# Per-batch hand-over from cross attention to causal attention, with the causal stage's weight plan moved up one step

## The chip, the cores and the metric

The program runs on all 8 cores of one Trainium2 chip; each core works on 2 of the 16 batches and there is no exchange between cores. The metric is the device time of the slowest core, in microseconds (us).

## What is computed

Two layers on x (16 batches, 128 tokens, 256 channels) with a context of the same shape. Each line adds to x:

```python
x = x + gamma * attention_8_heads(layernorm(x), ctx, ctx)   # stage a
x = x + moe_16_experts_top4(layernorm(x))                   # stage b
x = x + cross_attention_fp8(layernorm(x), ctx)              # stage c
h0 = layernorm(x)                                           # stage d: causal attention
h  = h0 + causal_attention(rmsnorm(h0, norm1_w))            # 16 heads, 4 key/value heads, rotary
x  = x + h + moe_8_experts_top2(rmsnorm(h, norm2_w))        # stage e
```

The change lies between stage c and stage d, and in the plan of weight transfers of stage d.

## The kernel before

The kernel is written engine by engine: each stage appends its instructions to the five engines, and semaphores order them across engines. A stage's inner loop is `ticks`: a list of (lag, function) pairs, in which function f of step u is issued at tick u + lag. The order within a tick is the order of that list, on each engine. Cross attention (stage c) has 16 steps: 8 groups of heads times 2 batches. Causal attention (stage d) has 8: 4 groups times 2 batches, step u working on group u // 2 and batch u % 2. Its names begin with `da_`, those of cross attention with `ca_`.

**Weights.** All weights stream through 16 slots in SBUF as numbered chunks: 36 to 43 belong to stage d (even ones `in_d_w`, 128x1536; odd ones `in_d_wo`, 128x1024) and 44 to 59 to stage e (`in_e_w`, 128x1536). Each chunk passes three operations: a DMA on POOL's queue that brings it in as bf16 (`load`, L195, tile `w_upper`); on ScalarE its negative (`negate`, L211, `w_lower`); and a second DMA that adds the float32 original onto that negative, so that `w_lower` becomes the rounding remainder (`lower`, L220). A load of chunk n waits until chunk n - 16 is used and chunk n - 4 is negated; a lower waits for its negation. Three tables, `LOADS`, `LOWERS` and `NEGATES`, say at which step of a stage POOL and ScalarE issue each of these; step -1 is ahead of the stage's first step. POOL runs `planned` (L228) after its two rotary additions of a step, ScalarE runs `negate_planned` between the evacuation of the transposed probabilities and the exponentials of the score step before (`exps`, L1537).

**Hand-over.** At the end of stage c VectorE waits for the last output projection, adds the 512 columns of both batches onto x (L1694), and `double_norm` takes both batches' statistics (L1042 to L1051), POOL their inverse roots (L1031), VectorE both normalised batches (L1019, tile `m_norm`), TensorE four transposes (L1073), ScalarE the scaling by channel (L1232), VectorE the split into two bf16 parts (L1240, L1242), then both batches of h0 (`first_norm`). After this come the first projections of stage d (L1421), which need all three of Q, K and V weights and, for the key half, both batches' parts. TensorE runs matmuls on a tile of zeros (`still`, L104, `keep_clock`) where it would idle.

The lines of `ticks` stages that the prediction's steps follow:

```python
stages = [(3, concat), (0, value), (1, evac_qk), (2, evac_prob), (0, negate), (1, exps)]      # ScalarE
stages = [(2, reciprocal), (2, scaled), (3, second_part), (0, rotary_q), (0, rotary_k), (1, minimum)]  # VectorE
stages = [(0, rotate(0)), (0, rotate(1)), (0, fetch)]                                          # POOL
stages = [(0, project_q), (0, project_kv), (1, turn_qk), (2, turn_prob), (3, out_proj), (1, scores),
          (2, weighted)]                                                                       # TensorE
```

Each `scores` step of stage d opens with one matmul of the mask (L1446), so that these rows count the steps. `turn_prob` (L1458) transposes the probabilities.

Of the kernel before, what the change touches and what calls it, by code (L numbers as in the profile page):

```python
# [17 lines left out]
P = 128  # L18
# [116 lines left out]
class Weights:  # L135
# [17 lines left out]
        "d": {-1: [43, 44], 0: [45, 46], 1: [47], 2: [48, 49], 3: [50], 4: [51], 5: [52], 6: [53], 7: [54]},  # L153
# [4 lines left out]
        "d": {-1: [39, 40], 0: [41, 42], 1: [43], 2: [44, 45], 3: [46], 4: [47], 5: [48], 6: [49], 7: [50]},  # L158
        "e": {-1: [51, 52], **{u: [53 + u] for u in range(7)}},
# [3 lines left out]
        "d": {0: [41, 42], 1: [43, 44], 2: [45], 3: [46, 47], 4: [48], 5: [49], 6: [50], 7: [51]},  # L163
# [1047 lines left out]

class CausalTokens:


    def __init__(self, k: Kernel, w: Weights, scope, norms, src_ok):
        io, block = k.io, k.block
# [20 lines left out]
        def _(dve):  # L1237
            for g in range(B):
# [5 lines left out]
            first_norm(dve)  # L1244
# [16 lines left out]
def attention(k: Kernel, w: Weights, form, t, scope, target, heads=None):  # L1261
# [110 lines left out]
    def _(pe):  # L1372
        if cross:
            pe.wait_ge(heads.out, heads.FILLS)
        else:
            pe.wait_ge(consts, CONSTS)
# [64 lines left out]
        def scores(u):  # L1441
# [139 lines left out]
    def _(dve):  # L1581
# [109 lines left out]
        dve.wait_ge(*summed(STEPS - 1))  # L1691
        sums_ = F.rearrange("p (b d) -> p b d", b=B)
        if cross:
            dve.scalar_tensor_tensor(out=target[:], in0=sums_, scalar=k.cross.proj[:, 0:1], in1=target[:],  # L1694
                                     op0=ALU.mult, op1=ALU.add).then_inc(acc_ok, 1)
# [5 lines left out]
def program(nc, io, out):  # L1701
    with ExitStack() as ctx:
# [6 lines left out]
        with ExitStack() as scope:  # L1709
            x_ok, last_batch = layer0_attention(k, w, scope)  # L1710
# [80 lines left out]
```

## Time and profile before

| | |
|---|---|
| median of 3 runs | 391.81 us (391.8 to 392.99) |
| the profiled execution | 393.67 us |
| its span on the slowest core (core 7) | 391.9 us |
| spans of the 8 cores | 384.4 to 391.9 us |
| granted TensorE clock, mean by core | 0.974 (core 7) to 0.996 (core 6) |
| TensorE busy on core 7 | 358.0 us, 91% of the span |

The span runs from the first to the last instruction of a core. Rows are read as start in us from that core's first instruction, length, engine, line, operation, tiles written and read, and in brackets the idle time ahead of it and what ended that. In the stretch 226 to 325 us core 7 runs the tail of cross attention, the hand-over at 248 to 255, and causal attention to 318.

### The profile page before, as it was taken

To read this page: it belongs to the slowest core of one execution; us is meant where nothing else is said; L and a number is where in the kernel's file an instruction comes from. 1 tells how busy PE (TensorE), PEld (TensorE's weight loads), DVE (VectorE), ACT (ScalarE), POOL (GpSimd) and SP (SyncE) were. 2 spreads that over 40 slices of the span, in tenths; PEclk is the share of its full clock that TensorE was granted. 3 is DMA by queue.
4 is the path that set the end of the run, shared out by engine and by line. 5 is a ranking of instruction groups with operands and counts; after the bars stand their busy time and mean duration, and the time that the engine had idled before them with its cause. 6 is when DMAs were issued, how large, how long until landed. Compare 5 with 4: busy or idle time off the path is not lost.

```text
span 391.9 us, 8041 instructions; the slowest of 8 cores (384.4 to 391.9 us)
## 1 busy us (share of the span) xinstructions
PE 358.0 (91%) x2814; PEld 284.1 (73%) x2814; DVE 276.5 (71%) x855; ACT 247.6 (63%) x556; POOL 149.6 (38%) x199
## 2 busy tenths in 40 slices
PE   8999899999999878799999978776999879999996
PEld 3688478888874457688888866354766648888885
DVE  5866478999986867799999999655457444444444
ACT  1767067475556859989999983175778636653231
POOL 4343204224144154666565554274364231320000
PEclk9999799999999989999999999999799998999999
DMA  5999998999999996988675961739999953998000
GB/s 98 126 156 153 154 143 114 158 156 154 155 157 148 154 128 77 128 97 115 83 100 87 132 85 14 122 42 164 159 162 124 148 70 78 143 149 114 2 0 28
DMA packets 20808, 44.82 MB, mean 114 GB/s; under 512 B 4240, under 2 KB 5280, under 8 KB 20768
## 3 DMA queue, kind: packets, MB, share of 16 engines
q0 software_dynamic: 17280, 43.00, 77.9%
q1 hardware_dynamic: 3344, 1.04, 1.5%
q8 instruction: 23, 0.38, 0.4%
q10 hardware_dynamic: 144, 0.26, 0.2%
q14 instruction: 17, 0.14, 0.1%
HBM read 87.02 MB, written 0.26 MB: 223 GB/s over the span
## 4 chain that ended last, share of the span: by engine, by line
PE 38%; DVE 21%; issue 18%; POOL 12%; DMA 6%; ACT 4%; DVEq 0%; POOLq 0%; ACTq 0%
PE ps L716 15%; PE ps L753 5%; POOL ca_rstd L1353 5%; DVE ca_nq L1617 4%; DMA w_upper<-in_b_w 4%; DVE ca_stats L1591 3%; PE ps L104 3%; POOL w_upper L195 3%; PE ps L1421 3%; PE ps L1484 3%; POOL w_lower L220 3%; DMA w_upper<-in_e_w 2%; PE ps L1449 2%; DVE ca_y L1656 2%; DVE ca_mv L1601 1%
## 5 line engine op out<-in xcount | busy, mean ns | idle before, releaser
L716 PE MATMUL ps<-m_XT,w_upper 128*128 128x256 bf16 x512 | 87.1, 276 | 0.4 <-DVE m_XT L816 0.2
L211 ACT ACTIVATE w_lower<-w_upper 128x1536 bf16<-128x1536 bf16 (+2 forms) x52 | 70.2, 1356 | 3.8 <-DMA w_upper<-in_e_w 3.8
L716 PE MATMUL ps<-m_XT,w_lower 128*128 128x256 bf16 x256 | 70.5, 275 | 0.0
L716 PEld LDWEIGHTS ps<-m_XT,w_upper 128*128 128x128 bf16 x512 | 50.5, 99 | 7.4 <-DVE m_XT L816 1.0
L753 PE MATMUL ps<-w_upper,m_hT 128*128 128x256 bf16 x256 | 43.6, 273 | 0.8 <-DVE x L911 0.6
L1421 PE MATMUL ps<-w_upper,ct_xs 128*128 128x256 bf16 (+1 forms) x256 | 34.2, 249 | 1.1 <-DVE ct_xs L1199 1.1
L753 PE MATMUL ps<-w_lower,m_hT 128*128 128x256 bf16 x128 | 34.9, 273 | 0.0
L676 ACT ACTIVATE m_hT<-m_hid 128x512 bf16<-128x512 f32 x32 | 20.0, 626 | 22.2 <-DVE m_hid L877 15.3
L220 POOL DMA_DIRECT2D w_lower<-in_b_w x16 | 14.0, 872 | 47.1 <-ACT w_lower L211 31.8
L104 PE MATMUL ps<-still 128*128 128x512 bf16 x98 | 29.6, 444 | 1.2 <-DVE still L99 1.2
L890 DVE TENSOR_TENSOR m_hT<-m_hid,m_hT 128x512 bf16<-128x512 f32 x32 | 22.0, 687 | 11.9 <-ACT m_hT L676 11.9
L1334 POOL TENSOR_TENSOR ca_prob<-ca_prob,ca_rsum 128x512 f32<-128x512 f32 x16 | 16.9, 1058 | 33.3 <-DVE ca_rsum L1649 33.3
L1548 ACT ACTIVATE ca_qk<-ps,cs_hw 128x256 f32<-128x256 f32 (+1 forms) x64 | 27.8, 540 | 2.6 <-PE ps L1436 2.6
L1421 PE MATMUL ps<-w_lower,ct_xs 128*128 128x256 bf16 (+1 forms) x128 | 28.6, 248 | 0.0
L220 POOL DMA_DIRECT2D w_lower<-in_e_w x16 | 14.2, 890 | 36.8 <-ACT w_lower L211 36.8
L753 PEld LDWEIGHTS ps<-w_upper,m_hT 128*128 128x128 bf16 x256 | 24.9, 98 | 4.7 <-DVE m_hT L890 1.6
L716 PEld LDWEIGHTS ps<-m_XT,w_lower 128*128 128x128 bf16 x256 | 25.3, 99 | 3.2
L1353 POOL TENSOR_TENSOR ca_rstd<-ca_var,half 128x6 f32<-128x6 f32 x16 | 22.0, 1377 | 14.2 <-DVE ca_var L1609 14.2
L885 DVE TENSOR_TENSOR m_hid<-ps,m_sig 128x512 f32<-128x512 f32 x16 | 11.1, 692 | 23.0 <-ACT m_sig L668 22.9
L1421 PEld LDWEIGHTS ps<-w_upper,ct_xs 128*128 128x128 bf16 x256 | 23.0, 99 | 5.1 <-DVE ct_xs L1199 1.7
L1537 ACT ACTIVATE ca_prob<-ps,ca_nmax 128x128 f32<-128x128 f32 x64 | 22.8, 380 | 5.6 <-DVE ca_nmax L1642 5.3
L668 ACT ACTIVATE m_sig<-ps 128x512 f32<-128x512 f32 x16 | 9.6, 597 | 24.2 <-PE ps L716 23.9
(244 smaller groups left out, 912.2 us busy)
## 6 DMA issues: line engine op xcount, KB each, us to landing
w_upper<-in_b_w POOLq DMA_DIRECT2D x16, 384.0 KB, 13.0
w_lower<-in_b_w POOLq DMA_DIRECT2D x16, 384.0 KB, 12.2
w_upper<-in_e_w POOLq DMA_DIRECT2D x16, 384.0 KB, 10.0
w_lower<-in_e_w POOLq DMA_DIRECT2D x16, 384.0 KB, 10.4
w_upper<-in_c_w POOLq DMA_DIRECT2D x16, 320.0 KB, 8.5
w_lower<-in_c_w POOLq DMA_DIRECT2D x16, 320.0 KB, 6.0
w_upper<-in_d_w POOLq DMA_DIRECT2D x4, 384.0 KB, 7.4
w_lower<-in_d_w POOLq DMA_DIRECT2D x4, 384.0 KB, 7.0
```

What stands on the lines that cost most here:

```text
L104: pe.matmul(self.ps[:, bank, :], self.still[:, 0:P], self.still[:], start=True, stop=True)
L211: act.activation(self.parts[1][:, s, cols], self.parts[0][:, s, cols], ACT.Copy, scale=-1.0).then_inc(self.negated, 1)
L220: pool.dma_start(self.parts[1][:, s, cols], self.chunks[n], accum_op=ALU.add).then_inc(self.lower_in[r], 16)
L676: act.activation(hT[:, s, 0].rearrange("p f t -> p (f t)"), hid[:, s, :], ACT.Copy).then_inc(h_hi, 1)
L716: mm = pe.matmul(GU[:, 2 * (u % 2) + half, blocks(f)], w.part(a, FIRST + u, at, at + P), XT[:, b, ch, :], start=(ch == 0 and (a, b) == PRO ...
L753: mm = pe.matmul(OUT[:, e % 2 * B + t, 0:D], hT[:, u % 2, b, f, t * P:(t + 1) * P], w.part(a, FIRST + u, at, at + D), start=(part == 0 and ...
L890: dve.tensor_tensor(hT[:, s, 1].rearrange("p f t -> p (f t)"), hid[:, s, :], hT[:, s, 0].rearrange("p f t -> p (f t)"), ALU.subtract).then ...
L1334: eng.tensor_tensor(prob[:, p], prob[:, p], rsum[:, p, :, None].to_broadcast([P, 4, P]), ALU.mult).then_inc(p_ok, 1)
L1353: pool.tensor_tensor(rstd[:, p, :], var[:, p, :], k.half[:, 0:NH], ALU.pow).then_inc(rstd_ok, 1)
L1421: mm = pe.matmul(QKV[:, bank, lo * P:hi * P], tokens(which, xpart, ch, b), weights, start=(ch == 0 and (wpart, xpart) == PRODUCTS[0]), sto ...
L1537: ins = act.activation(prob[:, p, h, :], S[:, h * P:(h + 1) * P], ACT.Exp, bias=nmax[:, p, h:h + 1], scale=-1.0, accum_out=sums[:, p, h:h ...
L1548: ins = act.activation(qk[:, p, a:b, :].rearrange("p h d -> p (h d)"), TQ[:, a // 4, a % 4 * P:(a % 4 + b - a) * P], ACT.Identity, bias=hw ...
```

## The change

Three edits.

Of the tables, the causal stage gets a new entry, "drain", between steps -1 and 0: POOL issues it behind the two inverse roots of the hand-over, ScalarE ahead of its first work in stage d. What stood at step 0 moves there and most of the rest moves up by one step.

The hand-over is taken apart by batch (`BatchNorms`, a rewritten `CausalTokens`). VectorE adds the first batch's 256 columns among the last rounding instructions of cross attention (`added(0)`), takes that batch's statistics while TensorE does the last output projection, then adds the second batch and goes on by batch. The fillers on TensorE go from 14 and 3 to 2, 2 and 2.

TensorE's wait for the causal mask and the bf16 identity (`consts`, made by POOL) moves from the start of stage d to its first `scores`. POOL makes these now behind the "drain" transfers.

```diff
     LOADS = {
-        "d": {-1: [43, 44], 0: [45, 46], 1: [47], 2: [48, 49], 3: [50], 4: [51], 5: [52], 6: [53], 7: [54]},
+        "d": {-1: [43, 44], "drain": [45, 46], 0: [47, 48], 1: [49], 2: [50], 3: [51], 5: [52], 6: [53], 7: [54]},
...
     NEGATES = {
-        "d": {0: [41, 42], 1: [43, 44], 2: [45], 3: [46, 47], 4: [48], 5: [49], 6: [50], 7: [51]},
+        "d": {"drain": [41, 42], 0: [43, 44], 1: [45], 2: [46], 3: [47], 4: [48], 5: [49], 6: [50], 7: [51]},
...
+class BatchNorms:
...
+    def statistics(self, dve, g):
+
+        dve.bn_stats(self.stats[:, g, :], self.k.x[:, g, :]).then_inc(self.chain, 1)
+        dve.wait_ge(self.chain, 2 * g + 1)
+        dve.bn_aggr(self.mv[:, g, :], self.stats[:, g, :]).then_inc(self.chain, 1)
+        dve.wait_ge(self.chain, 2 * g + 2)
+        dve.tensor_scalar(self.var[:, g, 0:1], self.mv[:, g, 1:2], 1.0 + EPS, EPS * EPS, ALU.mult, ALU.add)
+        dve.tensor_scalar(self.var[:, g, 1:2], self.mv[:, g, 1:2], EPS, None, ALU.add).then_inc(self.var_ok, 1)
...
 class CausalTokens:
...
+        @block.gpsimd
+        def _(pool):
+            w.planned(pool, "d", -1)
+            for g in range(B):
+                norms.root(pool, g)
+            w.planned(pool, "d", "drain")
+
+        @block.tensor
+        def _(pe):
+            k.keep_clock(pe, 2)
+            for g in range(B):
+                pe.wait_ge(norm_ok, g + 1)
+                for c in range(DC):
+                    mm = pe.transpose(TP[:, g, c * P:(c + 1) * P], second[:, g, c * P:(c + 1) * P], ident[:])
+                mm.then_inc(turned, 1)
+                k.keep_clock(pe, 2)
 
         @block.scalar
         def _(act):
+            w.negate_planned(act, "d", "drain")
...
-            first_norm(dve)
+            norms.norm(dve, 0, 0, second).then_inc(norm_ok, 1)
+            dve.wait_ge(*src_ok)
+            norms.statistics(dve, 1)
+            split(0)
+            norms.norm(dve, 0, 1, second).then_inc(norm_ok, 1)
+            split(1)
+            for g in range(B):
+                ins = norms.norm(dve, 1, g, first)
...
-        else:
-            pe.wait_ge(consts, CONSTS)
...
             if not cross:
+                if u == 0:
+                    pe.wait_ge(consts, CONSTS)
...
+        def added(b):
+            dve.wait_ge(*summed(STEPS - B + b))
+            dve.scalar_tensor_tensor(out=target[:, b, :], in0=F[:, b * D:(b + 1) * D], scalar=k.cross.proj[:, 0:1],
+                                     in1=target[:, b, :], op0=ALU.mult, op1=ALU.add).then_inc(acc_ok, 1)
+
         def rounds(step):
 
             def f(u):
+                if step == 2 and u == STEPS - 1:
+                    added(0)
...
         if cross:
...
+            dve.wait_ge(acc_ok, 1)
+            norms.statistics(dve, 0)
+            added(1)
```

Where instructions stand: on ScalarE, from the last evacuation of cross attention (`ca_probT`) to the first exponentials of causal attention (`da_prob`); before:

```order
L1561 ACTIVATE ca_probT<-ps 128x512
L1226 UNCONDITIONAL_BRANCH
L1232 ACTIVATE dt_finT<-ps,s_d_chan 128x128 x4
L1505 UNCONDITIONAL_BRANCH
L1515 ACTIVATE da_v<-ps 128x128
L211 ACTIVATE w_lower<-w_upper 128x1024
L211 ACTIVATE w_lower<-w_upper 128x1536
L1515 ACTIVATE da_v<-ps 128x128
L1552 ACTIVATE da_qk<-ps 128x512
L1554 ACTIVATE da_qk<-ps 128x128
L211 ACTIVATE w_lower<-w_upper 128x1024
L211 ACTIVATE w_lower<-w_upper 128x1536
```

The same place on ScalarE now:

```order
L1621 ACTIVATE ca_probT<-ps 128x512
L1274 UNCONDITIONAL_BRANCH
L212 ACTIVATE w_lower<-w_upper 128x1024
L212 ACTIVATE w_lower<-w_upper 128x1536
L1281 ACTIVATE dt_finT<-ps,s_d_chan 128x128 x4
L1565 UNCONDITIONAL_BRANCH
L1575 ACTIVATE da_v<-ps 128x128
L212 ACTIVATE w_lower<-w_upper 128x1024
L212 ACTIVATE w_lower<-w_upper 128x1536
L1575 ACTIVATE da_v<-ps 128x128
L1612 ACTIVATE da_qk<-ps 128x512
L1614 ACTIVATE da_qk<-ps 128x128
```

The negations of chunks 41 and 42 moved ahead of `dt_finT`, those of 43 and 44 from step 1 to step 0; in step 1, ahead of the first `da_prob`, now stands the negation of chunk 45 alone.

On POOL, from the transfers of step -1 to the first rotary additions (`da_nq`) and step 0's transfers; before:

```order
L195 DMA w_upper<-in_e_w 128x1536
L1031 TENSOR_TENSOR dn_rstd<-dn_var,half 128x2 x2
L1339 UNCONDITIONAL_BRANCH
L1342 CAST da_identb<-ident 128x128
L1343 MEMSET da_mask 128x512
L1345 AFFINE_SELECT da_mask<-da_mask 128x512
L1361 TENSOR_TENSOR da_nq<-da_ra,da_rb 128x512
L1361 TENSOR_TENSOR da_nq<-da_ra,da_rb 128x128
L220 DMA w_lower<-in_d_wo 128x1024
L220 DMA w_lower<-in_d_w 128x1536
L195 DMA w_upper<-in_e_w 128x1536 x2
```

The same place on POOL now:

```order
L196 DMA w_upper<-in_e_w 128x1536
L1236 TENSOR_TENSOR dn_rstd<-dn_var,half 128x2 x2
L221 DMA w_lower<-in_d_wo 128x1024
L221 DMA w_lower<-in_d_w 128x1536
L196 DMA w_upper<-in_e_w 128x1536 x2
L1397 UNCONDITIONAL_BRANCH
L1400 CAST da_identb<-ident 128x128
L1401 MEMSET da_mask 128x512
L1403 AFFINE_SELECT da_mask<-da_mask 128x512
L1419 TENSOR_TENSOR da_nq<-da_ra,da_rb 128x512
L1419 TENSOR_TENSOR da_nq<-da_ra,da_rb 128x128
```

Four transfers (lowers of 41 and 42, loads of 45 and 46) moved ahead of the mask and of step 0's additions; behind these additions now follow the lowers of 43 and 44 and the loads of 47 and 48.

On VectorE, from the last rounding of cross attention to the first rotary product (`da_ra`); before:

```order
L1089 TENSOR_SCALAR ca_big<-ca_big 128x512
L1090 TENSOR_TENSOR ca_y<-ca_y,ca_big 128x512
L1091 TENSOR_TENSOR ca_cat<-ca_y,ca_big 128x512
L1694 SCALAR_TENSOR_TENSOR x<-ps,cs_proj,x 128x512
L1038 UNCONDITIONAL_BRANCH
L1042 BN_STATS dn_stats<-x 128x6 x2
L1046 BN_AGGR dn_mv<-dn_stats 128x2 x2
L1049 TENSOR_SCALAR dn_var<-dn_mv 128x2
L1051 TENSOR_SCALAR dn_var<-dn_mv 128x2
L1019 TENSOR_SCALAR m_norm<-x,dn_mv,dn_rstd 128x256 x2
```

The same place on VectorE now:

```order
L1722 SCALAR_TENSOR_TENSOR x<-ps,cs_proj,x 128x256
L1090 TENSOR_SCALAR ca_big<-ca_big 128x512
L1091 TENSOR_TENSOR ca_y<-ca_y,ca_big 128x512
L1092 TENSOR_TENSOR ca_cat<-ca_y,ca_big 128x512
L1227 BN_STATS dn_stats<-x 128x6
L1229 BN_AGGR dn_mv<-dn_stats 128x2
L1231 TENSOR_SCALAR dn_var<-dn_mv 128x1
L1232 TENSOR_SCALAR dn_var<-dn_mv 128x1
L1722 SCALAR_TENSOR_TENSOR x<-ps,cs_proj,x 128x256
L1285 UNCONDITIONAL_BRANCH
L1240 TENSOR_SCALAR m_norm<-x,dn_mv,dn_rstd 128x256
L1227 BN_STATS dn_stats<-x 128x6
```

One addition of 512 columns became two of 256, the first of them ahead of three rounding instructions; the first batch's statistics stand ahead of the second addition, and the second batch's statistics behind the first batch's normalisation.

## Rows read from the trace of the kernel before

**Rows 1.** Cores view: span and mean granted TensorE clock.

```profile
core 7: 391.9 us, clock 0.974
```

**Rows 2.** Chain of waits, core 7, 225 to 292: start us, us, what.

```profile
259.62 9.68 DMA w_upper<-in_e_w
```

**Rows 3.** ScalarE in order of time, core 7, 251 to 270.

```profile
251.89 1.50 ACT L1232 ACTIVATE dt_finT<-ps,s_d_chan 128x128 f32<-128x128 f32 x4 [9.39 <-PE ps L1073]
...
260.21 2.43 ACT L211 ACTIVATE w_lower<-w_upper 128x1024 bf16<-128x1024 bf16 x2
262.53 0.37 ACT L1537 ACTIVATE da_prob<-ps,da_nmax 128x128 f32<-128x128 f32 x1
...
269.32 1.48 ACT L211 ACTIVATE w_lower<-w_upper 128x1536 bf16<-128x1536 bf16 x1 [3.01 <-DMA w_upper<-in_e_w]
```

**Rows 4.** VectorE in order of time, core 7, 245 to 268.

```profile
245.67 0.29 DVE L1089 TENSOR_SCALAR ca_big<-ca_big 128x512 f16<-128x512 bf16 x1
...
248.03 0.75 DVE L1694 SCALAR_TENSOR_TENSOR x<-ps,cs_proj,x 128x512 f32<-128x512 f32 x1 [1.14 <-PE ps L1484]
248.81 0.75 DVE L1042 BATCH_NORM_STATS2 dn_stats<-x 128x6 f32<-128x256 f32 x2
...
250.89 0.74 DVE L1019 TENSOR_SCALAR m_norm<-x,dn_mv,dn_rstd 128x256 f32<-128x256 f32 x2 [0.77 <-POOL dn_rstd L1031]
...
255.36 0.69 DVE L1630 TENSOR_TENSOR da_ra<-ps,s_d_cos 128x512 f32<-128x512 f32 x1 [0.40 <-PE ps L1421]
...
261.69 0.69 DVE L1642 TENSOR_REDUCE da_nmax<-ps 128x4 f32<-128x512 f32 x1 [1.52 <-PE ps L1449]
...
266.82 0.69 DVE L1642 TENSOR_REDUCE da_nmax<-ps 128x4 f32<-128x512 f32 x1
```

**Rows 5.** TensorE in order of time, core 7, 265 to 291.

```profile
265.02 0.66 PE L1458 MATMUL ps<-ident,da_prob 128*128 128x128 f32 x4 [0.87 <-DVE da_prob L1334]
265.52 0.38 PE L1446 MATMUL ps<-da_mask,da_identb 128*128 128x512 bf16 x1
...
273.20 1.11 PE L1458 MATMUL ps<-ident,da_prob 128*128 128x128 f32 x4 [3.05 <-DVE da_prob L1334]
...
276.66 0.63 PE L1446 MATMUL ps<-da_mask,da_identb 128*128 128x512 bf16 x1
...
284.19 0.38 PE L1446 MATMUL ps<-da_mask,da_identb 128*128 128x512 bf16 x1
...
288.72 0.66 PE L1458 MATMUL ps<-ident,da_prob 128*128 128x128 f32 x4
...
290.64 0.38 PE L1446 MATMUL ps<-da_mask,da_identb 128*128 128x512 bf16 x1
```

**Rows 6.** Windows of 1 us, core 7: busy by engine, PEclk, DMA share, GB/s.

```profile
252.00:253.00 1.00, 0.77 (x5) 0.15 (x2) 0.27 (x1) 1.00 (x4) 0.84 (x2) 1.00 0.08 12
...
273.00:274.00 1.00, 0.80 (x4) 0.81 (x5) 1.00 (x3) 0.52 (x2) 0.09 (x1) 0.50 1.11 203
```

**Rows 7.** POOL in order of time, core 7, 241 to 260.

```profile
241.10 0.91 POOL L220 DMA_DIRECT2D w_lower<-in_d_wo  x1
...
250.13 1.53 POOL L1031 TENSOR_TENSOR dn_rstd<-dn_var,half 128x2 f32<-128x2 f32 x2 [6.00 <-DVE dn_var L1051]
...
258.43 0.91 POOL L220 DMA_DIRECT2D w_lower<-in_d_wo  x1
```

**Rows 8.** POOL, ScalarE and TensorE of core 6, in order of time.

```profile
254.00 0.91 POOL L220 DMA_DIRECT2D w_lower<-in_d_wo  x1
264.81 1.48 ACT L211 ACTIVATE w_lower<-w_upper 128x1536 bf16<-128x1536 bf16 x1 [2.92 <-DMA w_upper<-in_e_w]
268.68 0.66 PE L1458 MATMUL ps<-ident,da_prob 128*128 128x128 f32 x4 [2.97 <-DVE da_prob L1334]
```

**Rows 9.** POOL and ScalarE of core 5, in order of time.

```profile
255.03 0.91 POOL L220 DMA_DIRECT2D w_lower<-in_d_wo  x1
267.60 1.48 ACT L211 ACTIVATE w_lower<-w_upper 128x1536 bf16<-128x1536 bf16 x1 [4.67 <-DMA w_upper<-in_e_w]
```

More of the change, by code:

```diff
@@ L157 @@
         "c": {**{u: [24 + u] for u in range(12)}, 13: [36], 14: [37], 15: [38]},
-        "d": {-1: [39, 40], 0: [41, 42], 1: [43], 2: [44, 45], 3: [46], 4: [47], 5: [48], 6: [49], 7: [50]},
-        "e": {-1: [51, 52], **{u: [53 + u] for u in range(7)}},
+        "d": {-1: [39, 40], "drain": [41, 42], 0: [43, 44], 1: [45], 2: [46], 3: [47], 4: [48], 5: [49], 6: [50],
+              7: [51]},
+        "e": {-1: [52], **{u: [53 + u] for u in range(7)}},
     }
@@ L1209, in _, with __init__, root, norm @@
             second_part(3)
+class BatchNorms:
+    def __init__(self, k: Kernel):
+        sb = lambda n, s: k.sb(k.ctx, f"dn_{n}", s)
+        self.k = k
+        self.stats = sb("stats", [P, B, 6])
+        self.mv = sb("mv", [P, B, 2])
+        self.var = sb("var", [P, B, 2])
+        self.rstd = sb("rstd", [P, B, 2])
+        self.chain, self.var_ok, self.rstd_ok = (k.sem(f"dn_{n}") for n in ("chain", "var_ok", "rstd_ok"))
+    def statistics(self, dve, g):
[5 more added lines that the diff above has]
+        dve.tensor_scalar(self.var[:, g, 1:2], self.mv[:, g, 1:2], EPS, None, ALU.add).then_inc(self.var_ok, 1)
+    def root(self, pool, g):
+        pool.wait_ge(self.var_ok, g + 1)
+        pool.tensor_tensor(self.rstd[:, g, :], self.var[:, g, :], self.k.half[:, 0:2], ALU.pow).then_inc(self.rstd_ok, 1)
+    def norm(self, dve, j, g, dst):
+        dve.wait_ge(self.rstd_ok, g + 1)
+        return dve.tensor_scalar(dst[:, g, :], self.k.x[:, g, :], self.mv[:, g, 0:1], self.rstd[:, g, j:j + 1],
+                                 ALU.subtract, ALU.mult)
 class CausalTokens:
-    def __init__(self, k: Kernel, w: Weights, scope, norms, src_ok):
-        io, block = k.io, k.block
+    def __init__(self, k: Kernel, w: Weights, scope, first, second, norms, src_ok):
+        io, block, ident = k.io, k.block, k.ident
         sb = lambda n, s, dt=F32: k.sb(scope, f"dt_{n}", s, dt)
@@ L1237, in _, with split @@
         def _(dve):
-            for g in range(B):
+            def split(g):
                 dve.wait_ge(fin_ok, g + 1)
@@ L1258, with attention @@
     tag, heads, vheads, groups = "d", 5, 1, 4
-def attention(k: Kernel, w: Weights, form, t, scope, target, heads=None):
+def attention(k: Kernel, w: Weights, form, t, scope, target, heads=None, norms=None):
     nc, io, ident, tag, block, ps = k.nc, k.io, k.ident, form.tag, k.block, k.ps
@@ L1476, in out_proj @@
             pe.wait_ge(cat_ok, u + 1)
+            if cross and u == STEPS - 1:
+                pe.wait_ge(acc_ok, 1)
             for j in range(4):
@@ L1690, in _ @@
         ticks(STEPS, stages, tail, EARLY)
[L1691 to L1692 removed]
         if cross:
[L1694 to L1698 removed]
+            dve.wait_ge(acc_ok, 1)
+            norms.statistics(dve, 0)
+            added(1)
+        else:
+            dve.wait_ge(*summed(STEPS - 1))
+            dve.tensor_tensor(target[:], F.rearrange("p (b d) -> p b d", b=B), target[:], ALU.add).then_inc(acc_ok, 1)
+    return acc_ok, B if cross else 1
 def program(nc, io, out):
@@ L1708, in program @@
         k.cross = CrossScales(k)
+        norms = BatchNorms(k)
         with ExitStack() as scope:
```

12 lines of the change are left out of this document (6 added, 6 removed).

## Prediction

> **What bounds the kernel now.** I read the cores view first, since the time is that of the slowest core: core 7 ends last [rows 1], and all times below are on its clock unless another core is named. Then the chain of waits through the place that the change touches. One link stands out: 9.68 us in which the chain lies on the transfer of one weight chunk for stage e [rows 2]. It is chunk 45, loaded behind step 0 of causal attention and due for negation on ScalarE in step 2. The list of ScalarE shows what this costs: it idles 3.01 us ahead of that negation [rows 3], and the exponentials of score step 1 stand behind it in its queue. They start only at the negation's end, near 270.7, while their minimum was ready at 267.5 (266.82 + 0.69) [rows 4]. TensorE then waits 3.05 us for the probabilities, and the matmuls after that run slowly: four transposes take 1.11 us where 0.66 is usual [rows 5], at a granted clock of 0.50 [rows 6], 1.2 instead of 2.4 GHz.
>
> So the causal stage has a hole, and I size it by the mask matmuls, one per score step. From step 1 to step 4 is 290.64 - 265.52 = 25.12 us; a settled step is 290.64 - 284.19 = 6.45 [rows 5]. Three such steps are 19.35. The hole is **5.6 us** (25.12 - 19.35 - 0.2; the 0.2 is the negation of a chunk, which even without a wait would end at 266.3 + 1.4 = 267.7, 0.2 behind the minimum). Of it the slow clock is 2.6: from the transposes to the next mask takes 3.46 instead of 1.92 (273.20 to 276.66, 288.72 to 290.64), and the interval after it 7.53 instead of 6.45 [rows 5].
>
> **The table edit.** It takes the hole away if the chunks arrive a step sooner. Each operation is only moved; the count of transfers and negations stays. Negations 41 and 42 go to the stretch in which ScalarE waits 9.39 us for the hand-over's transposes; they cost 2.4 there [rows 3] and are hidden. In step 0 those of 43 and 44 take the place of 41 and 42, the same sizes. In step 1 one of 1.48 replaces two of together 2.43 [rows 3].
>
> The question is chunk 45, which now has to be there in step 1 instead of 2. The nearest row for its way is the same set of four transfers in the same order (lower 41, lower 42, loads 45 and 46): issued from 258.43 on [rows 7], chunk 45 in at 269.32 [rows 3], 10.9 us. Cores 6 and 5 show 10.8 and 12.6 [rows 8, 9]. Now POOL issues this set behind the second inverse root, which I put at 250.9 below. The set ahead of it, issued from 241.10 on [rows 7], has ended soon after that: the DMA share is 0.08 in the microsecond from 252 on [rows 6]. So I take 10.9 again, the core that ends last: chunk 45 at 261.8, its negation done at 263.2. Before, the exponentials of step 0 began at 262.53 [rows 3]. **They begin 0.6 us later than now**, and all behind them with them. Bounds: no delay if the chunk comes 2 us sooner; 1.7 more with core 5's 12.6. Core 5 itself is 3.4 us ahead of core 7 here (255.03 against 258.43) [rows 7, 9], so its 1.7 doesn't make it the last.
>
> The Trainium skill gives such a load a shorter way: DMA: Bandwidth & Descriptors, section Anatomy of one DMA, has a fixed 2.0 us plus bytes over 436 GB/s for a transfer that POOL issues. For 384 KB that is, as an estimate, 2.9 us from issue; chunk 45 would be there well ahead of its need, and the sum would be that of rival A. The trace disagrees for a load that is third in a set of four: 9.68 us [rows 2].
>
> Later chunks: 46 comes behind 45 and is due a step later. 47 and 48 are issued behind step 0, where 45 and 46 are now, and due in steps 3 and 4. Past the arrival of 45 the queue has 46, the lowers of 43 and 44 and then 47 to move, 1,408 KB. The set from 241.10 moved 1,280 KB in under 11 us, its start included [rows 6, 7]: 117 KB per us at least; at most I take the 203 of [rows 6]. That is 7 to 12 us, 47 in at 269 to 274. ScalarE's turn for it is near 273 (266.3, where its idle time of [rows 3] begins, plus a step and the shift). I count nothing, and keep the miss for rival B.
>
> On POOL the set stands ahead of the identity, the mask and step 0's rotary additions. Four issues of 0.91 [rows 7] end by 254.5; three small operations, which I bound by the roots' 0.77 each, by 256.8. The first additions are wanted near 256. They may be late by 0.7; the cover is the wait for chunk 45, 1.5 us long (261.7 to 263.2, next part). The mask itself is first needed near 260.
>
> **The hand-over edit.** VectorE's addition of 512 columns takes 0.75, the two batches' statistics 0.75, the two normalisations 0.74 [rows 4]; by batch I take half, 0.4. The first addition goes in at 245.67, ahead of three rounding instructions, so cross attention's last output projection ends 0.4 later, at 248.4. Meanwhile VectorE takes the first batch's statistics, and POOL's root (half of 1.53 [rows 7]) ends at 248.8. Second addition to 248.85, first normalisation to 249.3, two transposes to 249.8, ScalarE's half of 1.50 [rows 3] to 250.7, split to 251.5. The second batch's statistics lie beside this, its root ends at 250.9: the start of the "drain" set.
> So the first batch is ready early, but its projection doesn't follow: TensorE has the second batch's transposes ahead of it in its order, and these wait for the normalisation that VectorE does behind the first split (251.9). VectorE in turn has the second split (to 254.0) and both batches of h0 (0.73) ahead of the first rotary product: 254.7 instead of 255.36 [rows 4]. **The edit is worth 0.65 us**, which reaches the minimum of step 0 (ready at 262.4 [rows 4], then 261.7). But the exponentials behind it wait for chunk 45 until 263.2, so in my sum it pays nothing beyond putting the set at 250.9.
>
> **Sum.** -5.6 from the hole, +0.6 from the later first exponentials: -5.0 on core 7, span 386.9 [rows 1]. The profiled execution goes from 393.67 to 388.7. It stands 1.86 above the median of the runs; with the same difference that gives 391.81 - 5.0 = **386.8 us**. What follows step 4 moves as a block.
>
> **Rivals.**
> A, chunk 45 in time. For it: the set meets a queue that has just been busy. Against: three cores show 10.8 to 12.6 us. The exponentials then start 0.7 sooner instead of 0.6 later: gain 5.6 + 0.7 = 6.3, 385.5.
>
> B, one more hole: chunk 47 misses, or TensorE's clock falls once more in step 1. TensorE waited 0.87 us for the first probabilities [rows 5], which grows by 0.6 to 1.3. Core 6 idled 2.97 us and its next transposes still took 0.66 [rows 8]; core 7 fell after 3.05 [rows 5]. So the wait would have to double. Price 2.6: 389.4. The other door to it is the fillers, 17 before and 6 now; TensorE's longest idle stretch in the new hand-over is from its fillers behind the first transposes (250.2) to 251.9, 1.7 us, short of both rows.
> The Trainium skill speaks against the change here: TensorE: Matmul & The Clock Gate, Part 1, calls the throttled state the default and activity what releases it, so fewer fillers risk the clock. By it the sum would be B's; the rows on 2.97 and 3.05 us put the fall beyond such a stretch.
>
> C, the hole only moves: with core 5's 12.6 us on core 7, the wait ahead of the first exponentials grows and the clock falls there: -5.6 + 0.6 + 1.7 + 2.6 = -0.7, 391.1. The edit would not do what it says.
>
> D, slower. Place: the negation of chunk 45 in step 1. If the set takes 16 us instead of 10.9, because its lowers and loads share the queue with the set before, the exponentials start 5.7 late and the clock falls: -5.6 + 5.7 + 2.6 = +2.7, 394.5. It decides from 13.3 us on (2.4 more than 10.9, with the 0.6 and the 2.6, eat the 5.6). For it: 12.6 on core 5 is not far. Against: no core reached it, and the queue empties just as the set starts [rows 6].
>
> **How the numbers follow.** Forecast 0.55, A 0.17, B 0.14, C 0.08, D 0.06. About 0.3% (1.2 us) is what a measurement of this kernel can tell from no change. Forecast, A and B are faster: 0.86; C the same: 0.08; D slower: 0.06. The range takes in A, the forecast and B, with half a microsecond at either end for the size of the terms: 385.0 to 390.0.
>
> **What would show it.** ScalarE's idle time ahead of the negation in step 1 about 2.2 us and ended by the DMA (it is free from 259.6), none ahead of that in step 2; mask matmuls about 6.5 us apart from step 1 on; granted clock 1.00 through the causal stage; the first rotary product 0.65 us sooner after the last rounding of cross attention. The prediction is wrong if that idle time is nil (A), if the clock falls or chunk 47 is waited for (B), or if a core that never had the hole becomes the last.

## The result, and the profile after

The changed kernel takes **388.62 us** in the median of five runs (lowest 387.92), the kernel before 391.97 beside it. In some executions the cores of one die run slower, whatever the kernel (two of these five, at 403 and 404 us), so the ratios are of the other executions, and the times below are taken over dies that did not. The median of the three others is 388.01, which is 3.96 us less than before; the ratio is 0.989 with a 95% interval of 0.986 to 0.992. The forecast was 386.8, a gain of 5.0. The direction and the range held, the gain is four fifths of the forecast one, and the forecast's ratio, 0.987, lies inside the interval. On a second chip the ratio is 0.988 (0.984 to 0.992).

The cores view of the profiled execution (388.01 us), against [rows 1]:

```profile
core 0: 382.6 us, clock 0.987
...
core 2: 381.6 us, clock 0.995
...
core 7: 385.7 us, clock 0.986
```

Core 7 ends last again, 6.2 us sooner. That flatters the change. A mark just ahead of it is the last smoothing of cross attention, VectorE's multiplication with which the last rounding starts. It began at 240.58, before at 244.29, so 3.7 us come from earlier stages, which the change does not touch. From there to the mask matmul of step 6 it is 57.5 us, before 58.3: only 0.8 is gained where the change lies, and 1.7 behind it. The mean over the eight cores falls from 388.6 to 383.8.

ScalarE on core 7, the rows that answer to [rows 3]:

```profile
253.05 2.42 ACT L212 ACTIVATE w_lower<-w_upper 128x1024 bf16<-128x1024 bf16 x2
...
260.98 1.48 ACT L212 ACTIVATE w_lower<-w_upper 128x1536 bf16<-128x1536 bf16 x1 [3.85 <-DMA w_upper<-in_e_w]
262.37 0.35 ACT L1597 ACTIVATE da_prob<-ps,da_nmax 128x128 f32<-128x128 f32 x1
...
266.05 1.48 ACT L212 ACTIVATE w_lower<-w_upper 128x1536 bf16<-128x1536 bf16 x1
```

The wait for chunk 45 has moved from step 2 to step 1 and stands ahead of the first exponentials. It is 3.85 us here, 0.9 to 2.3 on cores 1, 2, 3 and 6, nil on 0, 4 and 5. No later negation waits for a transfer on any core. The chain of waits has it as its longest link, where [rows 2] had 9.68:

```profile
248.17 12.79 DMA w_upper<-in_e_w
```

TensorE on core 7, against [rows 5]: the mask matmuls (L1504 now) and the first transposes:

```profile
257.19 0.39 PE L1504 MATMUL ps<-da_mask,da_identb 128*128 128x512 bf16 x1 [0.86 <-ACT da_qk L1614]
...
264.86 0.66 PE L1516 MATMUL ps<-ident,da_prob 128*128 128x128 f32 x4 [3.89 <-DVE da_prob L1392]
265.36 0.38 PE L1504 MATMUL ps<-da_mask,da_identb 128*128 128x512 bf16 x1
...
273.23 0.38 PE L1504 MATMUL ps<-da_mask,da_identb 128*128 128x512 bf16 x1
...
279.69 0.38 PE L1504 MATMUL ps<-da_mask,da_identb 128*128 128x512 bf16 x1
```

From step 2 on they stand 6.46 us apart. Step 1 to step 4 is 19.39 us on cores 0, 1 and 5 and 20.79 here, where the clock falls once more behind the 3.89 us of idling; it was 25.12. The hole is gone, and a smaller one stands a step ahead of it: step 0 to step 1 is 8.17 us (265.36 - 257.19), where 5.03 is usual.

The hand-over itself, in one-microsecond windows of core 7 and of core 2 (columns: busy share and count of PE, PEld, DVE, ACT, POOL; granted clock; DMA share; GB/s):

```profile
249.00:250.00 1.00, 1.00 (x4) 0.32 (x3) 0.59 (x2) 0.34 (x1) 1.00 (x5) 0.50 0.60 91
250.00:251.00 1.00, 1.00 (x3) 0.29 (x2) 1.00 (x3) 0.00 (x0) 1.00 (x3) 0.50 1.05 127
```

```profile
249.00:250.00 1.00, 1.00 (x7) 0.47 (x5) 0.12 (x1) 0.81 (x2) 1.00 (x4) 1.00 0.64 44
250.00:251.00 1.00, 1.00 (x7) 0.48 (x6) 0.97 (x3) 0.00 (x0) 1.00 (x4) 1.00 0.63 54
```

On core 7 TensorE runs the first projections at 1.2 GHz (0.50), on core 2 at 2.4. Such a fall between 248 and 259 us is on cores 0, 1, 4, 5 and 7; before, on none. It comes in two places. On cores 1 and 7 it follows the idle stretch ahead of the second batch's transposes (1.64 us), on cores 0, 4 and 5 a longer one ahead of step 1's projections (2.0 us, where the kernel before has 0.95). TensorE on core 7, then on core 0:

```profile
248.06 0.44 PE L1270 MATMUL ps<-ident,m_norm 128*128 128x128 f32 x2 [1.64 <-DVE m_norm L1240]
```

```profile
253.48 1.01 PE L1477 MATMUL ps<-w_upper,dt_nT 128*128 128x512 bf16 x2 [2.02 <-DVE da_rb L1693]
```

Cores 2, 3 and 6 have idle stretches of 1.64 and 1.90 us in these places and kept the full clock, so no run shows what tells the cores apart. The fall has a price: the first mask comes 15.9 us behind the last smoothing where the clock holds, 16.6 on cores 1 and 7, and 18.5 to 18.6 on 0, 4 and 5, whose clock had also fallen in the tail of cross attention (before, on cores 2 and 5, such a fall alone makes 17.0 of 16.1). POOL and VectorE at the same place on core 7, against [rows 4, 7]:

```profile
247.01 1.07 POOL L221 DMA_DIRECT2D w_lower<-in_d_wo  x1
247.63 1.38 POOL L221 DMA_DIRECT2D w_lower<-in_d_w  x1
248.17 1.94 POOL L196 DMA_DIRECT2D w_upper<-in_e_w  x2
249.26 1.16 POOL L1400 CAST da_identb<-ident 128x128 bf16<-128x128 f32 x1
249.50 1.53 POOL L1401 MEMSET da_mask<- 128x512 bf16 x1
```

```profile
250.07 1.11 DVE L1240 TENSOR_SCALAR h<-x,dn_mv,dn_rstd 128x256 f32<-128x256 f32 x2
252.18 0.69 DVE L1690 TENSOR_TENSOR da_ra<-ps,s_d_cos 128x512 f32<-128x512 f32 x1 [1.00 <-PE ps L1477]
```

The two batches of h0 take 1.11 us instead of 0.73, while POOL makes identity and mask beside them, and POOL's clearing of the mask takes 1.53. The set of four "drain" transfers is issued from 247.01 on; the negation of chunk 45 starts at 260.98, 13.97 us later. By its landing, chunk 45's way from the set's first issue is 13.95 us on core 7 and 10.5 to 11.7 on the seven others. Cores 0, 4 and 5 do not wait for it, but not because it comes sooner (10.5 to 11.0): the fallen clock has made ScalarE's turn for it later. Core 4, ScalarE, with no idle time ahead of the negation of chunk 45, which had landed at 257.8:

```profile
258.78 1.49 ACT L212 ACTIVATE w_lower<-w_upper 128x1536 bf16<-128x1536 bf16 x1
```

### The profile page after: what moved, and what is told of

Same layout as the page of the kernel before. It is cut to its first block, busy times and chain, and to the rows that moved or that the text cites. A ratio compares the mean times of both kernels' runs of the same rounds, so it can differ in the third digit from the quotient of the medians.

```text
span 385.7 us, 8024 instructions; the slowest of 8 cores (381.6 to 385.7 us)
## 1 busy us (share of the span) xinstructions
PE 351.5 (91%) x2803; PEld 280.3 (73%) x2803; DVE 277.0 (72%) x858; ACT 248.1 (64%) x556; POOL 150.7 (39%) x199
## 4 chain that ended last, share of the span: by engine, by line
PE 37%; DVE 20%; issue 16%; DMA 11%; POOL 10%; ACT 4%; DVEq 0%; POOLq 0%; ACTq 0%
PE ps L717 14%; PE ps L754 5%; POOL ca_rstd L1411 5%; DVE ca_nq L1677 4%; DMA w_lower<-in_b_w 4%; DMA w_upper<-in_b_w 4%; DVE ca_stats L1651 4%; DMA w_upper<-in_e_w 3%; PE ps L1477 3%; PE ps L1507 2%; PE ps L1544 2%; DVE ca_y L1716 2%; POOL w_lower L221 2%; PE ps L104 2%; POOL w_upper L196 2%
## 5 line engine op out<-in xcount | busy, mean ns | idle before, releaser
L717 PE MATMUL ps<-m_XT,w_upper 128*128 128x256 bf16 x512 | 85.5, 273 | 0.5 <-DVE m_XT L817 0.5
L677 ACT ACTIVATE m_hT<-m_hid 128x512 bf16<-128x512 f32 x32 | 20.1, 628 | 20.3 <-DVE m_hid L878 13.3
L104 PE MATMUL ps<-still 128*128 128x512 bf16 x87 | 25.3, 423 | 1.2 <-DVE still L99 1.2
```

Source lines behind the costliest of these rows:

```text
L104: pe.matmul(self.ps[:, bank, :], self.still[:, 0:P], self.still[:], start=True, stop=True)
L677: act.activation(hT[:, s, 0].rearrange("p f t -> p (f t)"), hid[:, s, :], ACT.Copy).then_inc(h_hi, 1)
L717: mm = pe.matmul(GU[:, 2 * (u % 2) + half, blocks(f)], w.part(a, FIRST + u, at, at + P), XT[:, b, ch, :], start=(ch == 0 and (a, b) == PRO ...
```

## Experiments

The kernels ran on three chips, four on each, with the kernel before beside them. A kernel's time is the mean span over the four cores of an undisturbed die, averaged over the timed runs, with two standard errors; a difference has 0.4 to 0.8. The *stretch* is read in the profile: from the start of the last smoothing of cross attention (VectorE) to the mask matmul of step 6, mean over the cores that are undisturbed in it. *Way* is the part of it up to the first rotary product, on cores whose clock holds.

| kernel | before beside it | time | difference | stretch | way |
|---|---|---|---|---|---|
| before | | | | 58.8 | 11.08 |
| changed (second chip) | 387.0 ± 0.3 | 382.4 ± 0.6 | -4.7 | 53.9 to 54.9 | 10.91 |
| tables only | 387.6 ± 0.4 | 383.6 ± 0.5 | -4.0 | 54.5 | 11.17 |
| hand-over only | 387.6 ± 0.4 | 388.1 ± 0.6 | +0.5 | 59.2 | 10.51 |
| loads first | 387.6 ± 0.4 | 382.6 ± 0.7 | -5.1 | 53.3 | 11.42 |
| fillers | 387.6 ± 0.4 | 382.8 ± 0.6 | -4.8 | 53.9 | 10.91 |
| loads first, fillers | 387.0 ± 0.3 | 381.9 ± 0.3 | -5.1 | 53.4 | 11.42 |
| the same, identity and mask first | 387.0 ± 0.3 | 381.7 ± 0.4 | -5.4 | 53.2 | 10.56 |
| changed, identity and mask first | 387.0 ± 0.3 | 384.1 ± 0.3 | -3.0 | 56.1 | 10.51 |
| loads first in steps 0 to 2 too | 387.7 ± 0.7 | 381.1 ± 0.4 | -6.6 | 52.0 | 10.56 |
| the same, tail fillers | 387.7 ± 0.7 | 380.7 ± 0.4 | -7.0 | 52.0 | 10.56 |
| old hand-over, tables, loads first | 387.7 ± 0.7 | 381.6 ± 0.5 | -6.0 | 53.4 | 11.21 to 12.18 |
| before, loads first in step 0 | 387.7 ± 0.7 | 386.5 ± 0.2 | -1.2 | 58.4 | 11.08 |

**Which edit carries the gain.** Tables only: the old hand-over, and in it

```diff
+            w.planned(pool, tag, "drain")
...
+            w.negate_planned(act, "d", "drain")
```

behind POOL's two roots and ahead of ScalarE's scaling, with the three new tables and the wait for identity and mask moved to the first mask matmul.

> The old hand-over (both batches together, 17 fillers) with the new tables: POOL issues the drain set behind its second root, ScalarE negates 41 and 42 ahead of the scaling, and the wait for identity and mask stands at the first mask matmul. Theory: the tables carry nearly the whole gain. The hole from step 1 to step 4 is gone (masks 19.4 us apart on an undisturbed core, 25.1 before), chunk 45 is waited for ahead of its negation in step 1 (1 to 4 us, by core), and TensorE's clock does not fall in the hand-over, since the fillers are back. Mean over the eight cores 384 to 385.5 us (before 388.6, after 383.8), slowest core 387.5 to 390 in the timed runs. Rival: the tables need the head start that the batch-wise hand-over gives POOL; then the wait for 45 is over 4 us on most cores, the clock falls behind it, and the mean is over 386.5 us.

Masks 1 to 4 stand 19.4 us apart on the cores where all are recorded, and the wait for 45 is 0.95 to 3.44 us. Core 7:

```profile
259.51 1.48 ACT L212 ACTIVATE w_lower<-w_upper 128x1536 bf16<-128x1536 bf16 x1 [3.44 <-DMA w_upper<-in_e_w]
```

-4.0 us: the theory holds, the tables carry the gain. Hand-over only is the changed kernel with the tables of before (no "drain" entries).

> The new hand-over with the old tables. Theory: the hole stays, since chunk 45 is still issued behind step 0; the first rotary product comes 0.2 us sooner than before and no more, and on the cores where TensorE's clock falls in the hand-over about 0.5 later. Mean over the cores 388 to 389 us (before 388.6), slowest core 391 to 393, no difference that can be measured. Rival 1: the hand-over edit is worth the 0.65 us of the prediction or more once nothing waits behind it: mean 387.5 to 388. Rival 2: the hand-over edit brought the gain and the tables little: mean under 386.

No measurable difference, and the wait for chunk 45 stands at its old place with 3.3 to 4.3 us. On the way the theory's 0.2 us missed: on core 1, whose clock holds, it is 10.51 us, 0.57 less than before, and h0 takes 0.73:

```profile
254.45 0.73 DVE L1239 TENSOR_SCALAR h<-x,dn_mv,dn_rstd 128x256 f32<-128x256 f32 x2
255.50 0.69 DVE L1689 TENSOR_TENSOR da_ra<-ps,s_d_cos 128x512 f32<-128x512 f32 x1 [0.32 <-DVE h L1239]
```

On the seven others the clock falls in the hand-over and the way is 11.5 to 13.4 us.

**Why chunk 45 takes so long.** Loads first:

```diff
-            w.planned(pool, "d", "drain")
+            for n in w.LOADS["d"]["drain"]:
+                w.load(pool, n)
+            for n in w.LOWERS["d"]["drain"]:
+                w.lower(pool, n)
```

> The changed kernel with the order within the drain set turned round: loads 45 and 46 first, then the lowers 41 and 42, which nobody needs before group 2. Theory: chunk 45's long way is its place as third in the queue. It comes in 3 to 5 us sooner (way of 6 to 9 us from the set's first issue, 10.7 to 14.0 in the changed kernel), ScalarE's wait ahead of its negation in step 1 is nil on all cores, so is the fall of TensorE's clock there on cores 3, 6 and 7. Step 0 to step 1 by the masks 5.0 to 5.2 us on every core. Slowest core 2 to 3 us sooner than the changed kernel (386 to 387 in the timed runs), mean over cores 382.5 us (383.8). Rival 1: all transfers in flight share the bandwidth and the order of issue matters little: way still 10 to 13 us, time as the changed kernel. Rival 2: the wait moves to the lowers of 41 and 42 or to chunk 46 or 47: the wait in step 1 is nil, a new one as long stands in step 2, 3 or 4, time as the changed kernel.

The wait in step 1 is nil on all eight cores and step 0 to step 1 takes 5.03 or 5.04 us on all. DMA issues of the set on core 4 of the changed kernel, and below it on core 4 of this one (KB each, median us from issue to landing):

```profile
w_upper<-in_e_w POOLq DMA_DIRECT2D x2, 384.0 KB, 10.5
w_lower<-in_d_w POOLq DMA_DIRECT2D x1, 384.0 KB, 8.1
w_lower<-in_d_wo POOLq DMA_DIRECT2D x1, 256.0 KB, 5.9
```

```profile
w_upper<-in_e_w POOLq DMA_DIRECT2D x2, 384.0 KB, 6.6
w_lower<-in_d_w POOLq DMA_DIRECT2D x1, 384.0 KB, 11.7
w_lower<-in_d_wo POOLq DMA_DIRECT2D x1, 256.0 KB, 8.8
```

The four land in the order of issue, and chunk 45's way from the set's first issue falls on every core, from 10.5 to 14.0 us to 5.7 to 7.1: its place in the queue is the cause. Chunk 47 is waited for instead on three cores, for 0.1 to 1.1 us. Part of the gain is lost in the hand-over: the way is 11.42, since VectorE's second split (L1292) now stands beside POOL's identity and takes 0.76 instead of 0.30. The time, -5.1, is not measurably better than the changed kernel's -4.7.

**Why the clock falls.** Fillers:

```diff
-            k.keep_clock(pe, 2)
+            k.keep_clock(pe, 4)
...
-                k.keep_clock(pe, 2)
+                k.keep_clock(pe, 9 if g == 0 else 2)
```

> The changed kernel with 4 instead of 2 filler matmuls ahead of the first batch's transposes and 9 instead of 2 behind them, so that TensorE hardly idles there. Theory: the clock's fall in the hand-over, seen on five cores of the changed kernel and on none of the kernel before, comes from the idle stretches of 0.6 and 1.6 us that the removed fillers left. With them the granted clock is 1.00 from the last output projection to the first mask on all or nearly all cores, the first projections take 1.9 us instead of up to 3.2, and the cores that fell gain 0.5 to 1 us; mean over cores 383.2 to 383.6 us (383.8). The wait for chunk 45 stays and grows by what the hand-over gains. Rival 1: the fall has another cause (a fixed pattern of the throttle): it is there all the same on about as many cores. Rival 2: the fall costs nothing, since VectorE's h0 and chunk 45 cover it: clock 1.00, mean unchanged within 0.3 us.

In the hand-over the clock holds on all eight cores and the first projections take 2.11 or 2.12 us on all (up to 3.47 in the changed kernel); cores 0 and 4 fall earlier, in the tail of cross attention. The stretch of 1.64 us is gone; the one ahead of step 1's projections stays (1.82 to 1.90 us), and no core falls there either. So the removed fillers brought the fall in the hand-over. The gain is another matter: the time is level with the changed kernel's. The wait for chunk 45 is now nowhere nil (1.0 to 2.9 us), which takes back what the clock gives. Rival 2 is the better one on the price.

> The changed kernel itself, as the yardstick for the three that run beside it on this chip. It waits for chunk 45 in step 1 on most cores (0 to 4 us) and TensorE's clock falls in the hand-over on about half of them. By the theory it stands 1 us or so above the kernels with either repair, by the mean over the cores of an undisturbed die.

On that chip the changed kernel gains 4.7 us, level with either repair (5.1 and 4.8): the theory's 1 us did not show.

> Loads 45 and 46 ahead of the lowers, and the fillers in the hand-over. Theory: the two repairs act in different places and add up: no wait for chunk 45 (step 0 to step 1 by the masks 5.03 us on all cores, mask 0 to mask 7 41.2), clock 1.00 from the last output projection to the first mask, first projections 2.11 us on all cores, from the last smoothing of cross attention to the first rotary product 10.91 us on cores whose clock did not fall in the tail of cross attention. Mean over the cores of an undisturbed die 1.5 us under the changed kernel (about 382.0 where loads first alone had 382.5). Rival: the time won in the hand-over is lost to chunk 45, which then is wanted 0.5 us sooner: a wait of up to 0.5 us in step 1, and the mean no better than loads first alone.

Loads first and fillers in one kernel do not add up. There is no wait for 45 on any core, and no fall of the clock in the hand-over but on cores 0 and 5, where it comes at 254 to 260 us. But the way is 11.42 on all eight: the split and h0 beside POOL's identity set it, not TensorE (the next kernel shows it). The mean is no better than that of loads first alone, as the rival had it, though not by the wait that it named.

**What the identity costs.** The drain set is moved behind identity and mask, with both repairs kept:

```diff
                               pattern=[[0, 4], [-1, P]], channel_multiplier=1).then_inc(consts, 1)
+            for n in w.LOADS["d"]["drain"]:
+                w.load(pool, n)
+            for n in w.LOWERS["d"]["drain"]:
+                w.lower(pool, n)
```

> As the one with both repairs, and POOL makes identity and mask ahead of the drain set, not behind it. Theory on the hand-over edit: it is worth 0.57 us (the hand-over without a drain set had 10.51 from the last smoothing to the first rotary product, against 11.08 before), and the drain set eats 0.40 of it by moving identity and mask onto VectorE's two h0 normalisations, which then take 1.11 instead of 0.73. With identity and mask back behind the second root these take 0.73 again and the way is 10.51 on all undisturbed cores. Chunk 45 leaves 1.5 us later; the wait in step 1 stays nil if its way has that much slack, else it is up to 1 us. Mean 0.3 us under the kernel with both repairs. Rival: h0 is slow for another reason (the DMA writes that POOL has just issued): it stays at 1.1 and the way at 10.9, and chunk 45 only comes later.

Identity and mask take 0.34 and 0.51 us instead of 1.16 and 1.53, h0 0.73 to 0.79, and the way is 10.56 us. Core 7, POOL and then VectorE; and ScalarE on core 4, in step 3:

```profile
246.33 0.34 POOL L1399 CAST da_identb<-ident 128x128 bf16<-128x128 f32 x1
246.63 0.51 POOL L1400 MEMSET da_mask<- 128x512 bf16 x1
```

```profile
249.36 0.79 DVE L1240 TENSOR_SCALAR h<-x,dn_mv,dn_rstd 128x256 f32<-128x256 f32 x2
```

```profile
270.88 1.48 ACT L212 ACTIVATE w_lower<-w_upper 128x1536 bf16<-128x1536 bf16 x1 [3.68 <-DMA w_upper<-in_e_w]
```

The last row is a new wait, for chunk 47: 0.3 to 3.7 us on seven of eight cores. What the hand-over won, this took back: the time, 381.7, is not measurably below the 381.9 of the kernel with both repairs.

**The price of the wait.** The changed kernel with the set, lowers first, behind identity and mask:

> The changed kernel with identity and mask made ahead of the drain set, its order (lowers, then loads) and the few fillers kept: chunk 45 leaves 1.5 us later and is wanted up to 0.4 us sooner. This lengthens the disputed wait on purpose. Theory: the wait in step 1 decides and is paid in full: it grows by 1.5 to 1.9 us on every core (from 0 to 4 to some 1.5 to 5.5), TensorE's clock falls behind it on six or more cores, and the mean over an undisturbed die is 1.5 to 2.5 us above the changed kernel, about 385.5; rival D of the prediction comes near. Rival: the wait has cover (the chain in step 1 has slack): the wait grows, the masks from step 0 to step 7 by under half of it.

The wait grows to 1.5 to 4.6 us, by 1.5 in the mean (0.4 to 2.8 in the changed kernel on this chip), and the time to 1.7 ± 0.7 above the changed kernel: it is paid in full. The clock fell behind it on four cores (0, 4, 6, 7), not on six or more. Core 7:

```profile
260.25 1.48 ACT L212 ACTIVATE w_lower<-w_upper 128x1536 bf16<-128x1536 bf16 x1 [4.63 <-DMA w_upper<-in_e_w]
```

**The same cause a step later.** The kernel with both repairs, identity and mask first, and in `planned`

```diff
+        plans = [(self.lower, self.LOWERS), (self.load, self.LOADS)]
+        if tag == "d" and u in (0, 1, 2):
+            plans.reverse()
```

> Both repairs, identity and mask first, and loads ahead of lowers in steps 0 to 2 of causal attention too. The kernel without this last edit waits for chunk 47 ahead of its negation (2.3 to 3.7 us on four cores), which is rival B's first half: 47 stands behind the lowers of 43 and 44. Theory: the same cause as for chunk 45, the place in the queue. With loads first the wait for 47 is nil or under 0.5 us on all cores, mask 0 to mask 7 is 41.2 us on all, first rotary product 10.5 us behind the last smoothing. Mean over an undisturbed die 0.6 us under the kernel without it. Rival: the queue is simply full (each step brings about 640 KB in 6.45 us), and what a load gains a lower loses: the wait turns up at a lower that the projections of step 4 or 6 need, as idle time of TensorE, and the time stays.

No negation between 236 and 330 us waits for a transfer, on any of the eight cores, and the stretch is 51.9 to 52.1 us on the four undisturbed ones. ScalarE on core 0, negations of 43 to 47:

```profile
249.76 2.42 ACT L212 ACTIVATE w_lower<-w_upper 128x1024 bf16<-128x1024 bf16 x2
254.38 1.49 ACT L212 ACTIVATE w_lower<-w_upper 128x1536 bf16<-128x1536 bf16 x1
260.28 1.48 ACT L212 ACTIVATE w_lower<-w_upper 128x1536 bf16<-128x1536 bf16 x1
265.38 1.50 ACT L212 ACTIVATE w_lower<-w_upper 128x1536 bf16<-128x1536 bf16 x1
```

The rival's full queue did not show: nothing waits for the delayed lowers.

> As the kernel with loads first in steps 0 to 2, plus 8 filler matmuls ahead of the wait of the last output projection of cross attention, where TensorE idles 1.92 us in every kernel so far. The clock falls there, ahead of the hand-over, on one to three cores of every kernel, the one before included (cores 2 and 5 there), and these cores need 0.9 to 2 us more from the last smoothing to the first rotary product. Theory: the idle stretch is the cause; with the fillers there is no fall between 240 and 248 us on any core, and the way is 10.5 us on all eight. Mean over the cores 0.2 us lower, the slowest core up to 1. Rival: the fall comes from the thinly filled tail as a whole (0.5 to 1 us idle at several places): it still comes on one or two cores.

`k.keep_clock(pe, 8, 5)` ahead of the last output projection: no fall in the tail on any core, but none in its neighbour without these fillers either, nor with loads first and fillers, so this tells nothing of their effect. With -7.0 us it is the fastest kernel of the study, though not measurably faster than that neighbour (-6.6); the slowest core of the undisturbed die goes from 389.1 ± 1.2 to 381.8 ± 0.8.

> The old hand-over with its 17 fillers, the new tables, and loads 45 and 46 ahead of the lowers in the drain set. Theory: this takes from the change only what pays. No wait in step 1 (5.03 us from mask 0 to mask 1 on all cores; the tables alone had 5.3 to 7.7), clock 1.00 through the hand-over, mask 0 to mask 7 41.2. It should stand level with the kernel that has the new hand-over and both repairs, within 0.5 us of the mean over an undisturbed die, since the new hand-over is worth 0.17 us with identity and mask where they are. Rival: the batch-wise hand-over is worth more than that, since POOL issues the set earlier: it is 1 us or more slower.

The old hand-over with the tables and loads first: -6.0 us, the stretch that of its counterpart with the new hand-over (53.4). On cores 0 to 2 h0 came to lie beside POOL's identity (1.01 to 1.18 us) and the way is 12.2 or 12.3. The batch-wise hand-over adds nothing measurable here.

> The kernel before with one edit: in step 0 POOL issues loads 45 and 46 ahead of the lowers 41 and 42. Neither the tables nor the hand-over are touched; chunk 45 is still negated in step 2. Theory: the hole of the kernel before is the place of chunk 45 in the queue, so this alone takes most of it away. Its way shrinks from about 11 to 7 us, the 2.6 to 4.7 us of waiting in step 2 go to 0 to 1, no fall of the clock behind it; a wait for 47 may stay in step 3 or 4 as in the kernel before (0.3 to 2.9 us at the fifth and sixth negation). Mean over an undisturbed die 2 to 4 us under the kernel before. Rival: transfers share the bandwidth and only the tables' head start helps: wait in step 2 stays over 2 us, time as before.

The one edit to the kernel before (`plans.reverse()` at u == 0, old tables). This theory fell, with -1.2 us where it had 2 to 4: chunk 45 is in time on all cores, but 47 is late instead. ScalarE and TensorE on core 1:

```profile
268.24 1.50 ACT L211 ACTIVATE w_lower<-w_upper 128x1536 bf16<-128x1536 bf16 x1
274.20 1.48 ACT L211 ACTIVATE w_lower<-w_upper 128x1536 bf16<-128x1536 bf16 x1 [4.47 <-DMA w_upper<-in_e_w]
```

```profile
278.08 0.66 PE L1460 MATMUL ps<-ident,da_prob 128*128 128x128 f32 x4 [4.52 <-DVE da_prob L1336]
...
281.22 0.63 PE L1448 MATMUL ps<-da_mask,da_identb 128*128 128x512 bf16 x1
```

The hole only moves one step. In the old tables 47 and 48 are planned too late as well (ScalarE waits 2.63 us for 48 here), and the new ones move them all.

## Why the prediction was right, and where it was wrong

**The hole, -5.6 us: right.** Masks 1 to 4 stand 19.4 us apart on five cores, as the sum had it, and 20.4 to 20.8 on cores 3, 6 and 7, where the clock falls behind the wait. In the mean over the cores it is 19.8, before 25.4, which is 5.6 less. Tables only removes the hole too. No later chunk waits in the changed kernel ("47 and 48 I count nothing": right), though chunk 47 is near: loads first, a start 1.5 us later, or old tables, and it is late.

**"So I take 10.9 again": right for seven cores, wrong for the one that the sum was made for.** The way of chunk 45 was 10.5 to 11.7 us on cores 0 to 6 and 13.95 on core 7, past the 13.3 that rival D had as its threshold. On core 7 the first exponentials begin 21.79 us behind the last smoothing (262.37 - 240.58), before 18.24 (262.53 - 244.29): 3.55 later, not 0.6. Its stretch gains 0.8. That is rival C's number, 0.7, by luck: the way was longer than C's 12.6, and the clock's fall behind the wait cost 1.4 (20.79 - 19.39) and not 2.6. Why the way was 2 us longer on core 7 no run shows. "The queue empties just as the set starts" held for half of the cores: chunk 44, the last of the set ahead, landed 1.4 to 2.1 us behind the set's first issue on cores 0, 1, 4 and 5, but 3.3 to 4.3 on the others. That alone does not explain core 7, as core 3 has the same 4.3 and a way of 11.6.

What the prediction did not ask is the order within the set. Chunk 45 stood behind 640 KB of it, and in front of these it lands after 5.7 to 7.1 us. The estimate from the Trainium skill (DMA: Bandwidth & Descriptors, Anatomy of one DMA), 2.9 us, is far from both; the measured ways decide.

**"They begin 0.6 us later than now": in the mean it is 1.6, by two causes.** Over the eight cores the first mask comes 0.8 us later than before (17.1 us behind the last smoothing, before 16.3), by the clock's falls. Step 0 to step 1 takes 0.85 longer (5.99, before 5.14), by the wait for chunk 45. With the 5.6 of the hole that makes the 3.9 by which the stretch falls, from 58.8 to 54.9. The spans fell by 4.8 in these profiles and 4.7 on the second chip, near the forecast 5.0. In the profiles 0.8 of it lies outside the stretch, so this nearness is in part luck.

**"1.7 us, short of both rows": wrong.** The idle stretch behind the first transposes is 1.64 us, as forecast, and on cores 1 and 7 the clock fell all the same; on 0, 4 and 5 it fell behind the 2.0 us ahead of step 1's projections, a stretch that the prediction did not see. The fillers put the first right. The two rows of 2.97 and 3.05 us were taken for a bound, and a bound read from two idle stretches says nothing of several short ones in a row. The Trainium skill (TensorE: Matmul & The Clock Gate, Part 1) had spoken against the change here, and the trace agrees with it on the fall. By the prediction's own signs this counts against it, and so does the clock's fall behind the wait on cores 3, 6 and 7. Rival B's price of 2.6 was too high: the fall behind the wait cost 1.0 to 1.4 (20.4 to 20.8 instead of 19.4), and where the first mask came 2.6 later (cores 0, 4 and 5), the wait for chunk 45 was nil.

**"The hand-over edit is worth 0.65 us": nearly right alone, wrong in company.** Without the drain set it is 0.57, on the one core whose clock holds. With the set it is 0.17 on cores 2, 3 and 6, and on the five others the first rotary product comes 0.5 to 1.0 later than the 11.08 of before (on 0, 4 and 5 the fall in the tail has a share in this). The prediction asked whether POOL's identity and mask come late for the rotary additions, and not what they do to VectorE's h0 beside them.

## What to carry to other kernels

When a transfer is late, look at what is queued ahead of it, too: an operation that nobody needs soon belongs behind the one that is waited for. Here the earlier start alone was worth 4.0 us, the order alone 1.2, and both together 6.0. Where a wait differs from core to core, make the sum for several of them: the core that ends last in one execution need not be typical, and here most of its gain came from elsewhere. And when an instruction is moved in time, ask what stands beside it on the other engines at its new place.

## What the runs showed that I had not expected

VectorE's operations take longer where POOL's conversion and clearing run beside them, though neither waits for the other's data: the two normalisations 1.11 us instead of 0.73, a split 0.76 instead of 0.30. POOL's operations are longer too, the conversion of 128x128 1.16 us instead of 0.30, the clearing of 128x512 1.53 instead of 0.51. But each long one of these also stands right behind POOL's own issues of transfers, so no run tells whether VectorE lengthens them. The Trainium skill (SBUF — State Buffer, section SBUF: two separate sides) has the two engines share a pair of ports under an exclusive lock. The rows agree that one of the two can be held up and the other not: in the hand-over-only kernel a split takes 0.75 beside a conversion that keeps its 0.30 (cores 6 and 7).

The length of one idle stretch does not tell whether TensorE's clock falls. In the first row below (core 2 of the changed kernel with identity and mask first) it held behind 3.29 us; in the second (core 3 of the changed kernel) it fell behind 2.23, and four transposes took 1.09 instead of 0.66:

```profile
263.81 0.66 PE L1516 MATMUL ps<-ident,da_prob 128*128 128x128 f32 x4 [3.29 <-DVE da_prob L1391]
```

```profile
262.23 1.09 PE L1516 MATMUL ps<-ident,da_prob 128*128 128x128 f32 x4 [2.23 <-DVE da_prob L1392]
```

So the bound that the prediction drew between [rows 5] and [rows 8] was none.
